# Layer 0's head reordered: first query items, weight loads, bias rows, GpSimd's weight splits and the layout of the context keys

## The edit

- The statistics of chunk 1 move on DVE from before the low split of Wq to after the context keys; the residual of item 0 comes ahead of chunk 1's normalization. ACT finishes item 0 (parts 1 and 2) before it starts item 1; GpSimd does the third parts of items 0 and 1 before weight block 1.
- SP stores item 0 whole, then part 1 of item 1, then issues the loads of the stacked context keys, then parts 2 and 3 of item 1.
- Weight blocks 1 to 7 came in one load on SP; now blocks 1 and 2 come on SP and blocks 3 to 7 on ACT's queue, after its split of chunk 0. The bias rows (rowv, 896 KB) move from before the stores to after the loads of chunk 1's queries, and GpSimd's bias additions go together into step 8.
- The key columns of Wkv are permuted on the host to d outer, head inner, so that the stores to kc_parts need no rearrangement.
- Layer 1's context work on PE, DVE moves one step later. WARM goes from (36, 10, 18, 30) to (36, 10, 4, 24).

```diff
 NWB, ROUND, MLPB = 16, 8, 8
+FIRST_W = 3
...
         ld = {n: es.enter_context(nc.semaphore("ld_" + n))
-              for n in ("x0", "x1", "ctx", "wq", "wr0", "wr1_0", "wr1_1", "wr1_2", "wr1_3", "wc", "cols", "rows", "mlp1")}
+              for n in ("x0", "x1", "ctx", "wq", "wr0", "wr0b", "wr1_0", "wr1_1", "wr1_2", "wr1_3", "wc", "cols", "rows", "mlp1")}
         s_const = es.enter_context(nc.semaphore("s_const"))
...
             sp.dma_start(X[:, TPC:NT, :], x_d[CH:S, :].rearrange("(t p) c -> p t c", p=P)).then_inc(ld["x1"], 16)
-            sp.dma_start(RAW[:, 1:ROUND, :], w_d[:, 1:ROUND, :]).then_inc(ld["wr0"], 16)
-            sp.dma_start(rowv[:], rows_d.rearrange("(o r) c -> o r c", o=1).to_broadcast([P, len(ROWS), D])
-                         ).then_inc(ld["rows"], 16)
+            sp.dma_start(RAW[:, 1:FIRST_W, :], w_d[:, 1:FIRST_W, :]).then_inc(ld["wr0"], 16)
+
+            def bias_rows():
+                sp.dma_start(rowv[:], rows_d.rearrange("(o r) c -> o r c", o=1).to_broadcast([P, len(ROWS), D])
+                             ).then_inc(ld["rows"], 16)
...
                         sp.wait_ge(*cx[0]["c_p" + str(t + 1)].at(m + 1))
-                        sp.dma_start(kc_parts[:, t, 8 * m:8 * m + 8, :].rearrange("d h n -> h d n"),
-                                     KP[:, m, t, :]).then_inc(cst["c_store"].sem, 16)
+                        sp.dma_start(kc_parts[:, t, 8 * m:8 * m + 8, :], KP[:, m, t, :]
+                                     ).then_inc(cst["c_store"].sem, 16)
...
             context_keys()
-            sp_store(sp, (0, 1))
+            sp_store(sp, (0,))
+            sp_store(sp, (1,), (0,))
             context_stack()
+            sp_store(sp, (1,), (1, 2))
             queries0(0, 0)
...
             queries0(1, 1)
+            bias_rows()
             for u in range(3, C0.units):
...
             pe.wait_ge(s_identb, 1)
-            pe.wait_ge(*it["res"].at(2))
-            pe_context(pe, 1, 4, "tr")
             join(pe, cst, "c_stack")
...
                 if s == 0:
+                    pe.wait_ge(*it["res"].at(2))
+                    pe_context(pe, 1, 4, "tr")
+                if s == 1:
                     pe_context(pe, 1, 4, "k")
-                if s == 1:
+                if s == 2:
                     pe_context(pe, 1, 6, "v")
-                if s == 2:
                     join(pe, cx[1], "c_r c_v")
...
             act_split(act, A0[0])
+            nc.scalar.dma_start(RAW[:, FIRST_W:ROUND, :], w_d[:, FIRST_W:ROUND, :]).then_inc(ld["wr0b"], 16)
             context_k(0, 6)
...
                     act_part2(act, k)
-            parts((0, 1))
+            for k in (0, 1):
+                act_part1(act, k)
+                act_part2(act, k)
             join(act, A0[0], "xl")
...
             dve_norm(dve, A0[0])
-            dve.wait_ge(ld["x1"], 16)
-            dve.wait_ge(*cxn["c_n"].at(1))
-            join(dve, A0[0], "bn2")
-            dve_stats(dve, A0[1], ())
             dve.wait_ge(*split["w_high"].at(1))
...
             dve_context(dve, 0, 6, "k")
+            dve.wait_ge(ld["x1"], 16)
+            dve.wait_ge(*cxn["c_n"].at(1))
+            join(dve, A0[0], "bn2")
+            dve_stats(dve, A0[1], ())
+            dve_res(dve, 0)
             dve_norm(dve, A0[1], [(A0[0]["tr"], CT)])
-            dve_res(dve, 0)
             dve_res(dve, 1)
...
                     dve_project_stats(dve, P0[0], 2, M0[0], (A0[1]["bn2"], TPC))
-                if s == 0:
+                if s == 1:
                     dve_context(dve, 1, 4, "k")
-                if s == 1:
+                if s == 2:
                     dve_context(dve, 1, 6, "v")
...
                 else:
-                    pool.wait_ge(ld["wr0"], 16)
+                    pool.wait_ge(ld["wr0" if k < FIRST_W else "wr0b"], 16)
                 pool_weights(pool, split, 0, k, RAW[:, slot, :], k)
             pool.wait_ge(*split["w_low"].at(1))
-            join(pool, A0[1], "xn")
-            weights(1)
             for k in (0, 1):
                 pool_part3(pool, k)
+            join(pool, A0[1], "xl")
+            weights(1)
             weights(2)
-            weights(3)
             for k in (2, 3):
...
                 pool_cross_step(pool, C0, s)
-                if s in (1, 2, 3, 4):
+                if s in (0, 1, 2, 3, 4):
                     weights(s + 3)
-                if s == 5:
+                if s == 7:
+                    weights(8)
+                if s == 8:
                     pool.wait_ge(ld["rows"], 16)
+                    pool_bias(pj[id(P0[0])]["xb"], "l0_bproj", 0, TPC)
                     pool.wait_ge(*cx[1]["c_v"].at(1))
...
                                             ).then_inc(cx[1]["c_vb"].sem, 1)
-                if s in (5, 6):
-                    pool_bias(pj[id(P0[0])]["xb"], "l0_bproj", 2 * (s - 5), 2)
-                if s == 7:
-                    weights(8)
-                if s == 8:
                     pool_bias(pj[id(P0[1])]["xb"], "l0_bproj", TPC, 2)
...
                     pool_bias(pj[id(P0[1])]["xb"], "l0_bproj", TPC + 2, 2)
-                if s == 10:
-                    weights(9)
-                    weights(10)
+            join(pool, M0[0], "xl")
+            weights(9)
+            weights(10)
             pool_rstd(pool, M0[1])
...
-WARM = (36, 10, 18, 30)
+WARM = (36, 10, 4, 24)
...
     weights_mlp1 = np.concatenate([blocks(a[l1 + "mlp_w1"].T), blocks(a[l1 + "mlp_w2"].T)], axis=1)
-    weights_ctx = np.stack([a[l0 + "Wkv"], np.concatenate([a[l1 + "ca_wk"].T, a[l1 + "ca_wv"].T], axis=1)], axis=1)
+    by_d = np.array([(8 * m + h) * HD + d for m in range(CT) for d in range(HD) for h in range(8)])
+    wkv = a[l0 + "Wkv"]
+    wkv = np.concatenate([wkv[:, :D][:, by_d], wkv[:, D:]], axis=1)
+    weights_ctx = np.stack([wkv, np.concatenate([a[l1 + "ca_wk"].T, a[l1 + "ca_wv"].T], axis=1)], axis=1)
```

## The program it belongs to

```python
# layer 0: cross-attention to the context, then an MLP
xn = layernorm(x, ln1_w, ln1_b); yn = layernorm(y, ln2_w, ln2_b)
q = (xn @ Wq).reshape(B, N1, H, hd).transpose(0, 2, 1, 3)
kv = (yn @ Wkv).reshape(B, y.shape[1], 2, H, hd)
k = kv[:, :, 0].transpose(0, 2, 1, 3)
v = kv[:, :, 1].transpose(0, 2, 1, 3)
attn = softmax(einsum('bhqd,bhkd->bhqk', q, k) * scale)
o = einsum('bhqk,bhkd->bhqd', attn, v).transpose(0, 2, 1, 3).reshape(B, N1, C1)
x = x + (o @ Wproj + bproj)
x = x + (gelu(layernorm(x, ln3_w, ln3_b) @ W1 + b1) @ W2 + b2)
# layer 1: self-attention, cross-attention to the same context, an MLP
...
```

## Where the time went without the edit

| | before |
|---|---|
| median time of 3 runs | 281.06 us (280.4 to 282.25) |
| profiled execution: its own time | 281.58 us |
| its span on the slowest core (core 4) | 279.8 us |
| spans of the eight cores | 272.5 to 279.8 us |
| mean granted clock of the eight cores | 0.926 (core 4) to 0.956 (core 0) |
| busy on core 4: PE, DVE, ACT, POOL | 248.0, 154.8, 138.0, 111.4 us |

### One profiled run, no edit

One profiled execution on the slowest core, in us unless ns is written; L12 is line 12 of the kernel. 1 busy time (PEld: TensorE's weight loads), 2 busy tenths in 40 slices (PEclk: granted clock), 3 DMA queues, 4 the chain that ended last, 5 costly groups with the idle time before them and its releaser, 6 DMA issues.

```text
span 279.8 us, 4846 instructions; the slowest of 8 cores (272.5 to 279.8 us)
## 1 busy us (share of the span) xinstructions
PE 248.0 (89%) x1740; PEld 164.3 (59%) x1740; DVE 154.8 (55%) x307; ACT 138.0 (49%) x266; POOL 111.4 (40%) x181
## 2 busy tenths in 40 slices
PE   7699496999996999999996788999899888899895
PEld 5577362434454998978993335544344444766494
DVE  2286363344467648384518874667764455773532
ACT  1506304335866437447651333777778711353162
POOL 5137558343518079943022121431497843000300
PEclk9959965556999999999999997999999999999999
DMA  5984874623400000000394941455300000000001
GB/s 138 289 277 115 214 216 115 162 58 98 142 17 13 0 2 0 0 1 4 97 224 103 221 109 59 131 132 181 126 1 2 4 0 0 2 2 0 0 4 37
DMA packets 11059, 23.06 MB, mean 82 GB/s; under 512 B 2670, under 2 KB 7867, under 8 KB 10331
## 3 DMA queue, kind: packets, MB, share of 16 engines
q1 hardware_dynamic: 11035, 22.75, 29.7%
HBM read 18.58 MB, written 3.92 MB: 80 GB/s over the span
## 4 chain that ended last, share of the span: by engine, by line
PE 56%; DMA 14%; DVE 11%; ACT 6%; issue 5%; SPq 4%; POOL 3%; DVEq 0%; ACTq 0%; POOLq 0%
PE PS L357 6%; PE PS L358 5%; PE PS L359 5%; PE PS L565 5%; PE PS L539 4%; DMA STK<-q_parts 3%; DMA QS<-weights_ctx 3%; PE PS L481 3%; DMA PARTS<-weights_mlp 3%; PE PS L524 3%; PE PS L456 3%; DVE XTL L797 3%; PE PS L470 3%; DMA QS<-q_parts 2%; PE PS L409 2%
## 5 line engine op out<-in xcount | busy, mean ns | idle before, releaser
L737 ACT ACTIVATE PTG<-PS 128x512 f32<-128x512 f32 x64 | 34.8, 597 | 6.0 <-PE PS L539 5.7
L953 DVE TENSOR_REDUCE nmax<-PS 128x2 f32<-128x1024 f32 x25 | 30.4, 1222 | 11.6 <-PE PS L524 11.6
L839 DVE TENSOR_TENSOR GHL<-PTG,GHL 128x512 fp32r<-128x512 f32 (+1 forms) x24 | 17.3, 719 | 25.9 <-ACT GHL L687 25.9
L357 PE MATMUL PS<-XTH,WH 128*128 128x512 f32 (+1 forms) x72 | 27.0, 375 | 4.8 <-DVE XTL L797 4.8
L1005 POOL TENSOR_SCALAR var_eps<-mv 128x4 f32<-128x4 f32 (+1 forms) x8 | 2.1, 268 | 61.8 <-DVE mv L772 47.5
L358 PE MATMUL PS<-XTH,WL 128*128 128x512 f32 (+1 forms) x72 | 25.8, 358 | 0.0
L359 PE MATMUL PS<-XTL,WH 128*128 128x512 f32 (+1 forms) x72 | 25.6, 356 | 0.0
L539 PE MATMUL PS<-QS,STK 115*128 115x256 bf16 x128 | 23.5, 276 | 2.2 <-DVE nmax L953 2.1
L524 PE MATMUL PS<-STK,QS 112*128 112x512 bf16 x64 | 23.4, 388 | 2.3 <-DVE X L847 1.5
L704 ACT ACTIVATE PTG<-PS 77x512 f32<-77x512 f32 x32 | 17.3, 591 | 11.5 <-PE PS L456 11.4
L565 PE MATMUL PS<-PTG,VWT 128*32 128x256 f32 x256 | 20.9, 398 | 1.7 <-ACT OS L694 1.3
(11 more groups left out here) (149 smaller groups left out, 540.7 us busy)
## 6 DMA issues: line engine op xcount, KB each, us to landing
STK<-q_parts SPq DMA_DIRECT2D x8, 384.0 KB, 4.9
STK<-k_parts SPq DMA_DIRECT2D x8, 384.0 KB, 5.3
VWT<-weights SPq DMA_DIRECT2D x4, 512.0 KB, 3.6
PARTS<-weights_mlp SPq DMA_DIRECT2D x1, 2048.0 KB, 9.1
VWT<-weights SPq DMA_DIRECT2D x1, 1792.0 KB, 15.6
q_parts<-PARTS SPq DMA_DIRECT2D x12, 128.0 KB
k_parts<-PARTS SPq DMA_DIRECT2D x12, 128.0 KB
QS<-q_parts SPq DMA_DIRECT2D x4, 384.0 KB, 7.9
```

Source lines behind the costliest of these rows:

```text
L357: nc.tensor.matmul(out, lh, rh, start=(k == 0), stop=False)
L737: nc.scalar.activation(PT[:, k % EXPS, :], PS[:, st_bank(s, e), :], ACT.Exp, scale=SCALE).then_inc(C1["exped"].sem, 1)
L953: nc.vector.tensor_reduce(nmax1[:, c, q, j:j + 2], PS[:, smax_bank(m):smax_bank(m) + 2, :], AX.X, ALU.max, negate=True).then_inc(C1["maxed ...
```

## Forecast, written ahead of the run

TensorE, busy 248.0 of 279.8 us, was taken to wait in the first 35 us for a chain ending in a DMA. 1.5 + 2.0 = 3.5 us off, 0.5 us on; forecast 277.8 us, range 273.5 to 281.5.

## Measured

New time over old: 1.0091, so slower.

| | before | after |
|---|---|---|
| median time | 280.93 us (280.4 to 282.25, 4 runs) | 283.44 us (282.67 to 284.9, 4 runs) |
| profiled execution / its span | 281.58 / 279.8 us (core 4) | 283.89 / 282.1 us (core 6) |
| spans of the eight cores | 272.5 to 279.8 us | 273.8 to 282.1 us |
| granted clock of the eight cores | 0.926 to 0.956 | 0.927 to 0.936 |

The ratio is 1.0091, 95% interval [1.0053, 1.0128]: slower by 0.9%. The changed kernel was timed once more beside the kernel before on another chip, with 1.0119 [1.0030, 1.0207].

The account below looks back on a forecast made before the run.

Parts of the forecast that it names:

- 3.5 us off: Head, up to the first scores: earlier third parts, 1.5 us, plus key loads going ahead, 2.0 us, bring them 3.5 us earlier.
- 0.5 us on: SP's queue in attention: 0.9 MB of bias rows ahead of the later maxima rows costs perhaps 0.5 us.
- the key loads now go ahead, which takes their 2.0 us off as well: SP's queue before the first scores: key loads issued ahead of the last item stores take 2.0 us off.
- the earlier item parts: Items 0 and 1 in the head: third parts end at about 24.5 us instead of 26.05, counted as 1.5 us.
- fewer warming matmuls cost nothing behind the items: Kernel start: 4 warming matmuls for 18, item 0 some 3 us earlier, up to 2 us back within items, no later term.
- The way to the other side: Items into attention: slow clock lasts longer, rows behind bias load late; 5 us or more, 283 us; slower by over 1%: 0.09.
- what follows is mostly a TensorE chain and keeps it: After the first scores: mostly a TensorE chain, so the 3.5 us gain should be kept, less some for the bias rows.

## Looking back

### Why the prediction was wrong

The forecast was 277.8 us, 3 us faster; measured were 283.44 against 280.93 us, 0.9% slower. The forecast's own terms, 3.5 us off and 0.5 us on, give 278.1 us; the other 0.3 us has no term.

**The main cause, as far as the runs show it.** Of all the single edits put back, one alone takes the loss away: the count of the warming matmuls. With (36, 10, 18, 30) again in place of (36, 10, 4, 24), and everything else as changed, the kernel took 1.0013 [0.9968, 1.0059] of the kernel before, where the changed kernel took 1.0091 [1.0053, 1.0128] and, on another chip, 1.0119 [1.0030, 1.0207]. Three of its executions, of 284.0 to 285.2 us, are not in that ratio; with them it is 0.4% above the kernel before. How the lower count costs this is not shown, and the intervals overlap, so it is the best supported cause and not a proven one.

**The second part.** The 896 KB load of the bias rows was moved into the attention stage, on the queue that also carries the small rows of maxima. On a core whose clock is already full, TensorE gets to the next unit's scores before those rows have landed, stands still for 3 to 7 us (4.7 us on the slowest core, 1.6 us at most on any core of the kernel before), and drops to half clock. Over all profiles, cores with an early full clock took 48.3 us from the first scores to the MLP with the load at the start and 54.3 us with it late. In the time less is seen of it: with this load and the weights back in place, two executions took 280.0 and 281.0 us, against 281.8 to 284.5 for the changed kernel and 279.2 for the kernel before on the same chip, about half of the loss. Cores that wait are mostly ones that were ahead, and in three of the seven profiles with the load late the slowest core was not among them. The Trainium skill ("TensorE: Matmul & The Clock Gate", section "HAM oscillation — how this bites in real kernels") describes waits for DMA between groups of matmuls that drop the clock each time; the trace agrees for the one wait that it shows, with a granted clock of 1.00 from 55 to 59 us, 0.59 in the 4 us of the wait's end and 0.50 after it.

**The step that failed: "costs perhaps 0.5 us".** The prediction saw that the bias rows stand ahead of later maxima rows in the queue, and put 0.5 us on it. It measured 3 to 7 us of standing still on 19 of the 56 cores of seven profiles with that load late on SP's queue, plus the clock; the part of it in the kernel's time is not isolated. The load's time to landing, 16.2 us at the start of the kernel before and 8.0 us in its new place, says how much can be exposed. On the slowest core of the changed kernel TensorE came to the scores at about 56.4 us and the rows landed at 61.0, so 4.7 of their 7.86 us were exposed.

**The step that failed second: "the key loads now go ahead, which takes their 2.0 us off as well".** They were issued ahead of item 1's last stores, but they need the keys to have landed, and on half of the cores these landed late: on the slowest core the queue stood 3.2 us, and item 1's stores, ready at 24.8 us, went out from 28.3. First scores: 34.5 us before and 34.6 after in the mean of eight cores (33.7 in a second profile), where 3.5 us were forecast as the sum of this term and the earlier item parts. The weight load on ScalarE's queue held the keys up: it filled the DMA engines from 16 to 20 us (111 packets, against 22 of the other queue, in which 768 small ones were due). With the weights in one early load the first scores start at 32.2 us, 2.3 and 1.5 us earlier than in the two profiles; with the key loads behind all the stores, at 33.1 us, 1.5 and 0.6 us earlier. The Trainium skill ("DMA: Bandwidth & Descriptors", section "Queues, rings and completion order") has each DMA engine take turns between queues, a whole packet of some 9 to 17 descriptors at a time. The load is 128 rows, 8 for each of 16 engines, and 111 of them took 86.2% of the engines' 4 us, which is 0.5 us each: an estimate of 4 us for an engine's 8. If these go as one turn the trace agrees, with 22 packets of the other queue in the 4 us and 730 in the next 2; no run shows where a turn ends.

**The step that failed third: fewer warming matmuls cost nothing behind the items.** The prediction took 1.5 us for the earlier third parts, and priced the lower count at up to 2 us within the items and at nothing after them. Within the items the price came out about right: from the start of item 0 to the end of the third parts it took 8.9 us in the mean, and 7.4 before. But with the warming matmuls put back alone, and item 0 at 17.9 and 16.9 us in two profiles and not at 15.8 and 15.9, the first scores come at 34.1 and 34.0 us, against 34.6 and 33.7: the 1 to 2 us of item 0 never reached them. And the time fell to 0.1 to 0.4% above the kernel before, so the lower count costs more than it buys.

**Where it was right.** With 4 warming matmuls in place of 18, item 0 starts at 15.8 us in the mean, not 18.1, and the third parts end at 24.8 us on the slowest core, for 24.5 forecast. The way to the other side that the prediction named, a slow clock that lasts and rows late behind the bias load, for 283 us, has the measured time, and both its parts have some support: the rows come late on 19 of 56 cores, and putting back the warming matmuls takes most of the loss away. That they come to just 283 us is luck, as neither was sized by itself, and the slow clock is not shown: from 29 to 68 us the mean clock is 0.64 and 0.67 in two profiles with the lower count, and 0.71 and 0.65 in two with the higher.

**A gain in the head is not kept.** The prediction said that what follows is mostly a TensorE chain and keeps it. With the weights in one early load the head was 1.5 us shorter than in the changed kernel on the same chip, and the time stayed as it was (1.0113 and 1.0119 of the kernel before), with the late bias load and the lower count of warming matmuls in both.

**What stays open.** By what mechanism the lower count of warming matmuls costs time: the mean clock from 45 to 68 us is 0.64 and 0.72 in the two profiles with the higher count, 0.64 and 0.69 in those with the lower. Whether it and the late bias rows add up or act together through the clock: the two parts found, most of the loss and about half of it, are more than the whole, and bias rows early together with the higher count was not tried. The reordered items, the permuted keys, GpSimd's order and the shift of layer 1's context work were never put back alone; with all of these, both moved loads and the higher count the kernel is 0.1 to 0.4% above the kernel before, so together they cost little.

### What to carry to other kernels

Matmuls whose result nobody uses may not be free to drop: time the kernel with and without them alone, before they go together with a reorder. Before a large load is moved out of a crowded head, look which small transfers follow it on its queue in the new place, and by how much the fastest core is ahead of them, not the slowest: the slack must be read at full clock. A wait that is put ahead of ready stores on an in-order queue costs what its slowest transfer takes, so an earlier issue only pays if its data have landed. Where the time is that of the slowest of several cores, a gain in the mean of a stage proves nothing until the spread of that stage is seen.

### What the runs showed of the hardware

- A load of 1280 KB on one queue all but stopped 768 packets of 154 bytes on the other for 4 us (core 6 of the changed kernel, 16 to 20 us): 86.2% of the engines' time for the one, 0.5% for the other. From 20 to 22 us the other queue moved 730 packets.
- In one profile a wait of 3.33 us, from 58.2 to 61.6 us, goes with a granted clock of 0.51 from 60 to 68 us and of 0.55 from 68 to 82 us, although TensorE was busy for 6.33 of the 8 and 13.89 of the 14 us.
- A small transfer (12 KB) that TensorE waits for 0.4 to 1.6 us in the kernel before took 7.86 us to land behind 896 KB more on its queue, and was waited for 4.7 us. With the 896 KB on ScalarE's queue, issued 4 and 7 us earlier on the two cores with an early clock, it took 5.70 and 5.08 us, and the longest wait was 2.0 us.
- The cores of one kernel differ by 6 to 11 us in one execution with equal work. In the kernel before 6.0 of its 7.3 us are there when the MLP of layer 0 starts (83.6 to 89.6 us), and the mean clock from 45 to 68 us, 0.51 on the slowest core and 0.91 on the one that is there first, goes with it.
